# A gated recurrence of 2,047 steps: one prefix scan for both batches, behind a transpose that writes with a stride

### What does this kernel compute?

```python
z = sigmoid(einsum('bld,ed->ble', x, Wg) + bg)
def step(h, inp):
    x_t, z_t = inp
    pred_x = h @ Wr.T + br
    error = x_t - pred_x
    h_new = decay_factor * h + one_minus * (z_t * error)
    return (h_new, h_new)
_, ys = jax.lax.scan(step, h0, (x_t_first, z_t_first))
y = moveaxis(ys, 0, 1)
y = (y - mean) * rsqrt(var + EPS) * ln_w + ln_b
y = einsum('bld,ed->ble', y, Wo) + bo
...
x = x + ga * y
h = _layernorm(x) * (1 + cb) + sb
x = x + gb * ffn(h)
```

### What was edited?

The ring and the constants get another order: the first part's blocks of both batches lie together (places 0 to 19), then the second part's (20 to 31). The transposes write with a stride of 10 and of 6 elements of 4 bytes, instead of contiguously, so that the products come to lie in that order, and one scan serves both batches. The scans' read of the products is then contiguous instead of at 16 elements. Counts of semaphores, TensorE's read stride (10 or 6 elements of bf16 instead of 16), ScalarE's and GpSimd's writes to the ring follow.

```diff
+KB = KC - KA
+def upos(k, b):
+    return 2 * KA * b + 2 * k if k < KA else 4 * KA + 2 * KB * b + 2 * (k - KA)
+def ustep(k):
+    return 2 * KA if k < KA else 2 * KB
...
+    tpa = s_tp[:, 2:2 + 64 * KA].rearrange("p (i k z) -> p k i z", i=32, z=2)[:, :, :, 0]
+    tpb = s_tp[:, 2 + 64 * KA:2 + 64 * KC].rearrange("p (i k z) -> p k i z", i=32, z=2)[:, :, :, 0]
...
-        ve.transpose(s_tp[:, 16:16 + 32 * KA], ps_sc[:, o:o + 32 * KA])._wait_ge(s_mm, t).then_inc(s_tr, 1)
-        for g in range(2):
-            sa = ve.tensor_tensor_scan(uv_st[:, cur + 16 * g:cur + 16 * g + 2 * KA],
-                                       s_tp[:, g:g + 32 * KA - 15:16],
-                                       s_cst[:, 16 * g:16 * g + 2 * KA], 0.0, ALU.mult, ALU.add)
-            if g == 0:
-                sa._wait_ge(s_tr, 2 * t - 1)
-            sa.then_inc(s_ya, 1)
-        ve.transpose(s_tp[:, 16 + 32 * KA:16 + 32 * KC], ps_sc[:, o + 32 * KA:o + 32 * KC]).then_inc(s_tr, 1)
-        for g in range(2):
-            sb = ve.tensor_tensor_scan(uv_st[:, cur + 16 * g + 2 * KA:cur + 16 * g + 2 * KC],
-                                       s_tp[:, g + 32 * KA:g + 32 * KC - 15:16],
-                                       s_cst[:, 16 * g + 2 * KA:16 * g + 2 * KC], 0.0, ALU.mult, ALU.add)
-            if g == 0:
-                sb._wait_ge(s_tr, 2 * t)
-            sb.then_inc(s_y, 1)
+        ve.transpose(tpa, ps_sc[:, o:o + 32 * KA].rearrange("p (k i) -> p k i", i=32))._wait_ge(s_mm, t).then_inc(s_tr, 1)
+        ve.tensor_tensor_scan(uv_st[:, cur:cur + 4 * KA], s_tp[:, 1:1 + 4 * KA], s_cst[:, 0:4 * KA],
+                              0.0, ALU.mult, ALU.add)._wait_ge(s_tr, 2 * t - 1).then_inc(s_ya, 1)
+        ve.transpose(tpb, ps_sc[:, o + 32 * KA:o + 32 * KC].rearrange("p (k i) -> p k i", i=32)).then_inc(s_tr, 1)
+        ve.tensor_tensor_scan(uv_st[:, cur + 4 * KA:cur + 32], s_tp[:, 1 + 64 * KA:1 + 64 * KA + 4 * KB],
+                              s_cst[:, 4 * KA:32], 0.0, ALU.mult, ALU.add)._wait_ge(s_tr, 2 * t).then_inc(s_y, 1)
...
-            yk = prev + 2 * k + 1
+            yk, us = prev + upos(k, 0) + 1, ustep(k)
             for j in range(4):
-                mm = te.matmul(ps_sc[32 * j:32 * j + 2, o:o + 256], uv_st[:, yk:yk + 17:16],
+                mm = te.matmul(ps_sc[32 * j:32 * j + 2, o:o + 256], uv_st[:, yk:yk + us + 1:us],
```

More of the change, by code:

```diff
@@ L221, in setup_vector @@
         for bb in range(2):
-            ve.tensor_copy(dec2[:, 16 * bb + 1:16 * bb + 16:2], vecs[:, DF:DF + 8])
+            ve.tensor_copy(dec2[:, 2 * KA * bb + 1:2 * KA * bb + 2 * KA:2], vecs[:, DF:DF + KA])
+            ve.tensor_copy(dec2[:, 4 * KA + 2 * KB * bb + 1:4 * KA + 2 * KB * bb + 2 * KB:2],
+                           vecs[:, DF + KA:DF + KC])
         for k in range(KC):
@@ L450, in yi @@
     def yi(k, b):
-        return 16 * b + 2 * k + 1
+        return upos(k, b) + 1
     def fc_last(j):
@@ L579, in pace_gpsimd @@
         if t < NCH * 128:
-            gp.wait_ge(s_y, 2 * t)
+            gp.wait_ge(s_y, t)
     def uv_gpsimd(gp, c, e, b):
@@ L584, in uv_gpsimd @@
         uv3 = uv_st[:, (c % 3) * US:(c % 3) * US + UV].rearrange("p (t x) -> p x t", x=32)
-        cu = 16 * b + 2 * e
+        cu = upos(e, b)
         hm = hmp[:, (n % 3) * 256 + b * 128:(n % 3) * 256 + (b + 1) * 128]
@@ L755, in step_vector @@
         ve.tensor_tensor(ps_sc[:, dp + 32:dp + 64], uv_st[:, prev:prev + 32], ps_sc[:, dp:dp + 32],
-                         op=ALU.mult)._wait_ge(s_y, 2 * t).then_inc(s_dp, 1)
+                         op=ALU.mult)._wait_ge(s_y, t).then_inc(s_dp, 1)
         if t % 128 == 0:
@@ L791, in main_vector @@
         ve.wait_ge(s_uv, KC)
-        ve.drain().then_inc(s_ya, 2)
-        ve.drain().then_inc(s_y, 2)
+        ve.drain().then_inc(s_ya, 1)
+        ve.drain().then_inc(s_y, 1)
         for w in range(NCH + LAG):
@@ L859, in gate_z_scalar @@
         uv3 = uv_st[:, (c % 3) * US:(c % 3) * US + UV].rearrange("p (t x) -> p x t", x=32)
-        cu = 2 * e
+        cu, us = upos(e, 0), ustep(e)
         sc.wait_ge(s_zmm, n + 1)
@@ L866, in gate_z_scalar @@
             sc.wait_ge(s_wo, 2 * (c - 2))
-        sc.activation(uv3[:, cu:cu + 17:16, :], z.rearrange("p (b t) -> p b t", b=NB), AF.Identity, bias=Z,
+        sc.activation(uv3[:, cu:cu + us + 1:us, :], z.rearrange("p (b t) -> p b t", b=NB), AF.Identity, bias=Z,
                       scale=vecs[:, OM + e:OM + e + 1])
@@ L1021, in step_tensor @@
                 if k == 0 and j == 0:
-                    mm._wait_ge(s_ya, 2 * t)
+                    mm._wait_ge(s_ya, t)
                 if k == KA and j == 0:
-                    mm._wait_ge(s_y, 2 * t)
+                    mm._wait_ge(s_y, t)
                 if k == KC - 1 and j == 3:
@@ L1073, in wo_tensor @@
         if k == 0 and b == 0:
-            te.wait_ge(s_y, 2 * 128 * (c + 1))
+            te.wait_ge(s_y, 128 * (c + 1))
             if c:
```

### What does the profiler show before the change?

One profiled execution on the slowest core, in us unless ns is written; L12 is line 12 of the kernel. 1 busy time (PEld: TensorE's weight loads), 2 busy tenths in 40 slices (PEclk: granted clock), 3 DMA queues, 4 the chain that ended last, 5 costly groups with the idle time before them and its releaser, 6 DMA issues.

```text
span 4400.9 us, 190612 instructions; the slowest of 8 cores (4386.8 to 4400.9 us)
## 1 busy us (share of the span) xinstructions
PE 4060.0 (92%) x79334; PEld 2504.8 (57%) x79334; DVE 3096.6 (70%) x16681; ACT 1367.8 (31%) x2306; POOL 822.5 (19%) x1264
## 2 busy tenths in 40 slices
PE   5758887899999999999999999999999999999996
PEld 1226555565656566565656565656565656565654
DVE  1249977777777777777777777777777777777760
ACT  1042046451515151514233242414151515121213
POOL 1211023220303030302121212122121212010212
PEclk9869999999999999999999999999999999999998
DMA  7415457623232414141323232232322232323235
GB/s 208 143 40 149 137 155 203 151 72 101 77 110 66 121 58 125 51 125 62 113 74 103 84 91 96 82 106 76 98 78 84 95 92 76 97 75 103 68 115 168
DMA packets 227275, 453.89 MB, mean 103 GB/s; under 512 B 55664, under 2 KB 56304, under 8 KB 223280
## 3 DMA queue, kind: packets, MB, share of 16 engines
q1 hardware_dynamic: 221312, 416.14, 31.8%
q0 software_dynamic: 5104, 25.55, 2.1%
HBM read 407.56 MB, written 33.55 MB: 100 GB/s over the span
## 4 chain that ended last, share of the span: by engine, by line
PE 66%; DVE 10%; ACTq 6%; ACT 5%; DMA 3%; issue 3%; POOL 1%; POOLq 0%; SPq 0%; DVEq 0%
PE ps_sc L1018 36%; PE ps_f L1124 11%; PE ps_p L1149 11%; ACTq L873 4%; PE ps_p L1085 3%; DVE s_tp L761 3%; DVE uv_st L763 3%; DVE h L716 2%; ACT actT L912 2%; DMA h<-W_proj 2%; PE ps_f L1129 1%; ACTq L864 1%; DMA h<-W_fc 1%; PE ps_f L1088 1%; DVE uv_st L771 1%
## 5 line engine op out<-in xcount | busy, mean ns | idle before, releaser
L1018 PE MATMUL ps_sc<-wrT,uv_st 128*2 128x256 bf16 x65504 | 2157.0, 273 | 88.1 <-DVE uv_st L763 28.5
L1018 PEld LDWEIGHTS ps_sc<-wrT,uv_st 128*2 128x2 bf16 x65504 | 1375.6, 84 | 839.8 <-DVE uv_st L763 638.9
L761 DVE STREAM_TRANSPOSE s_tp<-ps_sc 128x160 f32<-128x160 f32 x2047 | 715.6, 350 | 669.5 <-PE ps_sc L1018 668.2
L763 DVE TENSOR_TENSOR_SCAN uv_st<-s_tp,s_cst 128x10 bf16<-128x10 f32 x4094 | 544.5, 174 | 70.4
L1124 PE MATMUL ps_f<-actT,wring 128*128 128x256 bf16 x4096 | 586.5, 275 | 1.1
L771 DVE TENSOR_TENSOR_SCAN uv_st<-s_tp,s_cst 128x6 bf16<-128x6 f32 x4094 | 518.5, 168 | 69.7
L769 DVE STREAM_TRANSPOSE s_tp<-ps_sc 128x96 f32<-128x96 f32 x2047 | 545.1, 266 | 0.0
L1149 PE MATMUL ps_p<-wring,h 128*128 128x512 bf16 x2048 | 525.0, 381 | 0.9 <-DMA wring<-wqpr_h 0.9
L961 ACT ACTIVATE h<-ps_f,bfc_fm,vecs 128x256 bf16<-128x256 f32 x512 | 289.0, 565 | 750.4 <-PE ps_f L1129 750.1
L1124 PEld LDWEIGHTS ps_f<-actT,wring 128*128 128x128 bf16 x4096 | 364.7, 98 | 149.9 <-issue 111.9
L755 DVE TENSOR_TENSOR ps_sc<-uv_st,ps_sc 128x32 f32<-128x32 bf16 x2047 | 399.0, 195 | 65.5
(11 more groups left out here) (186 smaller groups left out, 2585.6 us busy)
## 6 DMA issues: line engine op xcount, KB each, us to landing
wring<-wqfc_h SPq DMA_DIRECT2D x512, 256.0 KB, 2.8
wring<-wqpr_h SPq DMA_DIRECT2D x512, 256.0 KB, 2.7
h<-W_fc SPq DMA_DIRECT2D x64, 512.0 KB, 4.4
h<-W_proj SPq DMA_DIRECT2D x64, 512.0 KB, 4.3
wmodf<-wmod POOLq DMA_DIRECT2D x24, 1024.0 KB, 7.4
xg<-x SPq DMA_DIRECT2D x32, 512.0 KB, 6.4
x<-x SPq DMA_DIRECT2D x32, 512.0 KB, 7.2
out<-x SPq DMA_DIRECT2D x32, 512.0 KB, 2.9
```

The lines of the kernel that those rows point to most:

```text
L761: ve.transpose(s_tp[:, 16:16 + 32 * KA], ps_sc[:, o:o + 32 * KA])._wait_ge(s_mm, t).then_inc(s_tr, 1)
L763: sa = ve.tensor_tensor_scan(uv_st[:, cur + 16 * g:cur + 16 * g + 2 * KA], s_tp[:, g:g + 32 * KA - 15:16], s_cst[:, 16 * g:16 * g + 2 * KA ...
L1018: mm = te.matmul(ps_sc[32 * j:32 * j + 2, o:o + 256], uv_st[:, yk:yk + 17:16], wrT[:, k * D + 256 * j:k * D + 256 * (j + 1)], start=(k == ...
```

### What were the times without the change?

| what | value |
|---|---|
| median of 3 runs | 4415.4 us (4406.33 to 4683.54) |
| profiled execution, its own time | 4402.45 us |
| span of its slowest core | 4400.9 us |
| TensorE matmul busy | 4060.0 us, 92% |
| VectorE busy | 3096.6 us, 70% |
| ScalarE, GpSimd busy | 31%, 19% |
| chain of waits: share of TensorE, VectorE | 66%, 10% |
| VectorE busy from 400 to 520 us | 113.58 of 120 us |
| a step and the next, in the FFN's stretch (2204 to 2208 us) | 1.95 us |
| a step and the next, with light work (2270 to 2276 us) | 1.80 us |

### What did the forecast say?

The prediction took the recurrence, 2,047 dependent steps of about 2 us, as the bound: 41 us from light steps plus 18 us from the first 128 steps, 4415 - 59 = 4356, taken as 4360 us, range 4335 to 4490.

### What happened to the run time?

Slower: a run takes 0.67% more time than it did.

The changed kernel is slower by 0.67%: the ratio to the kernel before is 1.0067, with a 95% interval of 1.0048 to 1.0086. Its median is 4442.06 us against 4408.17 us; the medians include some executions in a disturbed state, which the ratios and the ranges of times here leave out, and without those the changed kernel took 4431.53 to 4448.0 us and the kernel before 4403.74 to 4415.4 us. The profiled execution has a span of 4432.0 us, 31.1 us more than the 4400.9 us before. VectorE is busy for 3214.4 us (before 3096.6 us) although its trace has 4,092 instructions fewer.

A forecast was written before the change was run, and what follows sets the result against it.

The forecast's parts named there:

- a small penalty or none: Transposes' writes at 40 and 24 bytes: held likeliest to cost little or nothing, so given no term in the sum.
- the scans' read at 64 bytes: VectorE's scans before the change: four more elements read at 64 bytes cost 6 ns (174 against 168), no visible stride cost.
- The row that did show a strided write: ScalarE's write at 64 bytes: 1532 ns for 256 elements against 565 contiguous, 3.8 ns more per element.
- The 5100 us built on it: If VectorE pays 3.8 ns per element: first transpose +0.61 us, every step about +0.35 us; chance of slower 0.28.
- the middle case named in the prediction: Transposes' write at 1 ns per element: light steps +0.09 us, first 128 +0.1 us, near 4480 us; chance of slower 0.28.
- The gain from one scan: Light steps, where TensorE waits for VectorE's second scan: 0.07 us less each, 580 steps, 41 us.
- The scan of twenty: One VectorE scan replacing two of ten elements (0.26 us the pair), estimated at 0.19 us.
- The first 128 steps: VectorE 95% busy with the weights' maxima, so both pairs of scans count: 128 x 0.14 = 18 us won.
- FFN steps have slack: Steps carrying FFN work: TensorE still has queued matmuls, some 0.15 us slack after the scans, so no gain.
- the 9 us forecast: Second 128 steps, all counted as light steps winning 0.07 us each, within the 41 us term.

### Why was the prediction wrong?

The prediction was 4360 us, 1.25% under the 4415 us then measured; the median came out at 4442 us, a loss of 0.67% by the ratio.

The main cause: the transposes write their 4-byte elements 40 and 24 bytes apart, and on VectorE such a write costs about 0.7 ns more per element. The first transpose went from 350 to 469 ns. It lies ahead of the scan that TensorE waits for, so a light step (one in which TensorE has little other work) lost 0.12 us there and won only 0.06 us by the single scan. With the write at 8 bytes and nothing else changed (the right products left out) the kernel took 4364 us, ratio 0.9919, and the transpose 352 ns. So the single scans won some 36 us and the distance of the written elements took some 65 us (1.0067 less 0.9919, of some 4405 us).

- The step that failed is the one that held "a small penalty or none" on the strided write for likeliest, and so left it out of the sum. It rested on the scans' read at 64 bytes, where four more elements cost 6 ns. The read did not carry over to the write: scans of ten took 175 ns read contiguously and 176 ns at 64 bytes, while a transpose's write of 160 elements pays 119 ns.
- The row that did show a strided write was ScalarE's, 1532 ns for 256 elements at 64 bytes against 565 contiguous, 3.8 ns per element. It was right as a warning and wrong as a price: on VectorE the same distance costs (450 - 350)/160 = 0.6 ns per element. The 5100 us built on it was far off, and its own terms would have given more: 0.61 us less 0.07 won and 0.15 of slack is 0.39 us for an FFN step, not 0.35, and a light step has no slack to take off.
- Nearest to what happened was the middle case named in the prediction, 1 ns per element, 0.09 us on a light step and 4480 us, some 65 us lost; measured were 0.74 ns, 0.06 us and some 30 us. It was named, but it was not what the forecast rested on.
- The gain from one scan was right in kind and forecast too large. It was priced at 0.07 us in a light step and 59 us in all. With contiguous transposes and one scan for each part, the right products left out, many light steps took 1.738 us instead of 1.796, which is 0.06 us, but most of the first twenty steps of a block took 1.775, which is 0.02 (medians of the distance between the starts of the first transposes), and the whole took 4363 and 4370 us, some 38 us less than before. That these times lie close to the forecast of 4360 us is in part luck: the forecast started from 4415 us, and the executions beside these took 4396 to 4409 us.
- The scan of twenty was put at 0.19 us and took 0.205. The 6 ns between scans of six and ten were too short a measure for ten elements more.
- The first 128 steps were forecast to win 18 us, both scans' gain, because VectorE is busy there nearly all the time; they lost 7.3 us. By the starts of the transposes, averaged over the cores, this stretch took 246.7 us before, 239.2 with contiguous transposes and one scan, 270.5 with strided transposes and two scans, and 254.0 in the changed kernel. So this term too was mis-sized: without the strided write the gain is 7.5 us, 0.06 us a step and not 0.14, and TensorE's matmuls then hold 18% of the chain of waits from 400 to 520 us on the slowest core, where before they held none.
- That FFN steps have slack held: a block's 36 steps with the first FFN matmul took 70.65 us before and after, and still 70.65 us with the strided write and two scans, 0.12 us more on VectorE.
- The new order of ring and constants was taken as free, and it is: alone it gave a ratio of 1.0002 (0.9986 to 1.0017).

Steps 128 to 256 took 6.2 us less in the changed kernel although its transposes are longer. The traces of the other kernels say which half of the change that is. With two scans for each part the stretch took 294.4 us before, 294.0 with the new order alone and 298.2 with strided transposes; with one scan it took 286.9 with contiguous transposes, 285.4 with a write at 8 bytes and 288.2 in the changed kernel. The single scans win 7 to 10 us there, near the 9 us forecast (128 x 0.07), and the strided write takes only 1 to 4 us back, where 0.12 us a step would be 15. The cores of one execution lie up to 15 us apart in this stretch, so these are rough. Before, 30% of the chain of waits from 560 to 640 us is the loading of FFN weights, so the length is not set by VectorE's turn alone; why the strided write costs so little there stays open.

### What carries over to other kernels?

Before trading instructions for a strided write, look at the distance in bytes between neighbouring writes: for VectorE with 4-byte elements 8 bytes were free, 12 cost about 40% of the penalty, and 16 or more cost 0.6 to 0.75 ns for each element written, at every distance measured, up to 128 bytes. Count that over all the elements that the instruction writes, not over the few that are used: here 160 are written so that ten products can be used. Where one of two accesses must be strided, put the stride on the short one; the kernel before did, with ten elements read at 64 bytes at no visible cost. Whether a long strided read costs was not measured.

### What did the runs show of the hardware?

VectorE's write cost has a step between 8 and 16 bytes and is flat from there: 350, 351, 395, 464, 468, 462, 470 ns for 160 elements at strides of 1, 2, 3, 4, 5, 6 and 8 elements, 465, 459, 450 and 450 at 10, 12, 16 and 32. A plain copy from PSUM shows much the same increment (326 to 440 ns). ScalarE's write of bf16 at 64 bytes, 3.8 ns per element over a contiguous one, is about six times as dear; the two ScalarE instructions also differ in their function and in the memory they read, and what of it is the engine, the 2-byte type or these was not measured. A strided read of ten elements by a scan showed no cost (175 and 176 ns).
